# Multi-head stage of a four-layer graph network: rounding, row test, residual and output moved between engines

**Profiler page.** How to read it: one execution, slowest core, us unless ns; L and a number is a source line. 1 busy time by engine, 2 the same in 40 slices (tenths; PEclk the granted TensorE clock), 3 DMA queues, 4 the chain that set the end, 5 groups by cost and what they waited for, 6 DMA issues and landing times. The chain is left out here.

```text
span 3235.8 us, 66893 instructions
## 1 busy us (share of the span) xinstructions
PE 2945.2 (91%) x21760; PEld 2838.8 (88%) x21760; DVE 2753.8 (85%) x6342; ACT 1838.6 (57%) x4723; POOL 1312.6 (41%) x1282
## 2 busy tenths in 40 slices
PE   8999999999979999999899968999999978988886
PEld 8999999999979899899899868888888868877885
DVE  6878787777768888888888878999999979999998
ACT  4444444444445566556565556777777755555555
POOL 1333232323225445544544532333333325555555
PEclk9999999999989999999999989999999989999999
DMA  3111101010120110010011011111111111111111
GB/s 124 40 39 35 43 26 50 28 50 28 46 77 24 34 34 23 24 44 23 24 34 32 23 43 53 45 37 42 45 36 43 45 40 46 57 52 50 57 55 42
DMA packets 124127, 136.98 MB, mean 42 GB/s; under 512 B 8098, under 2 KB 124066, under 8 KB 124068
## 3 DMA queue, kind: packets, MB, share of 16 engines
q1 hardware_dynamic: 124068, 136.23, 13.5%
HBM read 81.67 MB, written 54.53 MB: 42 GB/s over the span
## 5 line engine op out<-in xcount | busy, mean ns | idle before, releaser
L147 PE MATMUL g_pj<-g_w_hi,g_h_hi 128*128 128x384 f32 x2112 | 735.5, 348 | 16.9 <-DVE g_v_f L1139 14.2
L147 PE MATMUL g_pj<-g_w_hi,g_h_lo 128*128 128x384 f32 x2112 | 712.9, 338 | 0.0
L147 PE MATMUL g_pj<-g_w_lo,g_h_hi 128*128 128x384 f32 x2112 | 485.1, 338 | 0.0
L147 PEld LDWEIGHTS g_pj<-g_w_hi,g_h_hi 128*128 128x128 f32 x2112 | 397.6, 188 | 30.2 <-DVE g_v_f L1139 27.1
L147 PEld LDWEIGHTS g_pj<-g_w_hi,g_h_lo 128*128 128x128 f32 x2112 | 397.9, 188 | 0.0
L147 PEld LDWEIGHTS g_pj<-g_w_lo,g_h_hi 128*128 128x128 f32 x2112 | 379.6, 188 | 0.0
L1507 POOL TENSOR_TENSOR mh_a_s<-mh_e_s,mh_rd 128x512 f32<-128x512 f32 x192 | 194.5, 1040 | 422.9 <-DVE mh_rd L1657 422.9
L996 ACT ACTIVATE g_v_hi<-g_v_f 128x384 fp32r<-128x384 f32 x384 | 196.9, 522 | 271.4 <-DVE g_v_f L1139 270.9
L939 POOL TENSOR_TENSOR g_own<-g_vself,g_bself 128x384 f32<-128x384 f32 x192 | 244.2, 1275 | 260.6 <-ACT g_vself L1006 260.6
L1144 DVE TENSOR_TENSOR g_v_lo<-g_v_f,g_v_hi 128x384 fp32r<-128x384 f32 x384 | 325.7, 865 | 7.7 <-ACT g_v_hi L996 6.4
L1565 ACT ACTIVATE mh_e_s<-mh_a_s,mh_nb 128x128 f32<-128x128 f32 x768 | 297.4, 397 | 7.9 <-DVE mh_nb L1639 7.9
(11 more groups left out here) (193 smaller groups left out, 8501.0 us busy)
## 6 DMA issues: line engine op xcount, KB each, us to landing
x<-o SPq DMA_DIRECT2D x96, 384.0 KB, 2.7
xin<-x SPq DMA_DIRECT2D x96, 384.0 KB, 3.5
xin<-in_x SPq DMA_DIRECT2D x32, 384.0 KB, 3.6
out_x<-o SPq DMA_DIRECT2D x32, 384.0 KB, 2.8
adjin<-in_adj SPq DMA_DIRECT2D x64, 128.0 KB, 3.2
adjin<-adj_t SPq DMA_DIRECT2D x64, 128.0 KB, 3.1
adj_t<-g_adj_t SPq DMA_DIRECT2D x32, 128.0 KB, 2.3
raw<-in_L_gnn_W_left SPq DMA_DIRECT2D x3, 576.0 KB, 4.8
```

What stands on the lines that cost most here:

```text
L147: last = pe.matmul(out, a, b, start=(first and i == 0), stop=(close and i == len(products) - 1))
```

**Timings so far.**

- median of 3 runs: 3232.73 us (3231.74 to 3233.54)
- span of the profiled execution: 3235.8 us
- PE (TensorE matmul): 2945.2 us, 91%
- DVE (VectorE): 2753.8 us, 85%
- ACT (ScalarE): 1838.6 us, 57%
- POOL (GpSimd): 1312.6 us, 41%

**Task.**

```python
def _L2_gnn_ref(x, encoding_bias, Wq, Wk, Wv, bv, Wo, bo):      # NUM_HEADS = 12, HEAD = 32
    q = (x @ Wq.T).reshape(B, N, NUM_HEADS, HEAD)
    k = (x @ Wk.T).reshape(B, N, NUM_HEADS, HEAD)
    v = (x @ Wv.T + bv).reshape(B, N, NUM_HEADS, HEAD)
    a = jnp.einsum('bnhd,bmhd->bhnm', q, k) * SCALE + encoding_bias[:, None, :, :]
    pad_mask = jnp.all(a == 0, axis=-1)
    a = jnp.where(pad_mask[..., None], -jnp.inf, a)
    a = jax.nn.softmax(a, axis=-1)
    a = jnp.nan_to_num(a)
    o = jnp.einsum('bhnm,bmhd->bnhd', a, v).reshape(B, N, HIDDEN)
    return o @ Wo.T + bo
...
x = _layernorm(x + _L2_gnn_ref(x, adj, ...), axis=-1)
```

**Patch.**

- The rounded input h_hi is written by ScalarE straight from PSUM, and VectorE takes the rest h_lo from PSUM too; the intermediate copy h_f and VectorE's cast are gone. The transposes of a visit's second element wait for the first element's h_lo.
- All-zero rows are found in another way: GpSimd adds the two halves of each score row, VectorE takes the minimum of the 64 pair sums and then the smaller of it and the negated maximum. A row is dropped unless that is below zero. The negated maximum is written by the reduction itself.
- The residual sum of the next input (keep_x) runs on GpSimd.
- The norm's variance step (out_variance) and the output run on ScalarE; VectorE makes the shift for it (out_shift). y and ymv have two buffers.

Declarations and the closing `last()` functions are cut.

```diff
--- before.py
+++ after.py
@@ -1507,26 +1503,48 @@
                     pool.tensor_tensor(a_s[b][:, heads], e_s[b][:, heads],
                                        rd[b][:, heads].unsqueeze(2).broadcast_to([P, HJ, S]), ALU.mult).then_inc(p_ready, 1)
 
+            def halve(b, v):
+
+                pool.wait_ge(a_ready, R * (GB * v + b + 1))
+                pool.tensor_tensor(a_half[b][:], a_s[b][:, :, 0:S // 2], a_s[b][:, :, S // 2:S],
+                                   ALU.add).then_inc(half_ready, 1)
+
+            def keep_x(it, p, v):
+                pool.wait_ge(x_loaded[p], base + 16 * it + 16)
+                pool.wait_ge(tp_ready, GB * (v + 1))
+                after(pool, wo_taken, GB * (v - 1))
+                pool.tensor_tensor(xres[p][:], xin[p][:], bo_row[:].unsqueeze(1).broadcast_to([P, GB, H]),
+                                   ALU.add).then_inc(xin_free[p], 1)
+
             def out_norm(v):
                 pool.wait_ge(yv_ready, v + 1)
+                after(pool, ynm_ready, v)
                 pool.tensor_tensor(yr[:], yv[:], mhalf_c[:], ALU.pow).then_inc(yr_ready, 1)
 
             def half(it, k, has_prev, has_next):
                 v = n * it + k
+                ni, np_ = next_of(it, k)
                 if has_prev:
                     normalise(0, v - 1)
                 if not first(it):
                     out_norm(v - 2)
                 if has_prev:
+                    halve(1, v - 1)
                     normalise(1, v - 1)
+                halve(0, v)
+                if has_next:
+                    keep_x(ni, np_, v + 1)
 
...
@@ -1538,9 +1556,9 @@
 
             def open_visit(b, v, k):
                 act.wait_ge(tp_ready, GB * v + b + 1)
-                after(act, h_ready, GB * (v - 1) + b + 1)
-                act.activation(h_f[:, :, b, :], a_bank(5 + 2 * b, k)[:, 0:H].rearrange("p (c s) -> p c s", c=KC),
-                               ACT.Copy).then_inc(f_ready, 1)
+                after(act, v_done, GB * v)
+                act.activation(h_hi[:, :, b, :], a_bank(5 + 2 * b, k)[:, 0:H].rearrange("p (c s) -> p c s", c=KC),
+                               ACT.Copy).then_inc(hh_ready, 1)
 
             def take_qk(c, k, v):
                 act.wait_ge(qk_done, KC * v + c + 1)
@@ -1565,8 +1583,22 @@
                     act.activation(e_s[b][:, h], a_s[b][:, h], ACT.Exp, bias=nb[b][:, h:h + 1],
                                    accum_out=esum[b][:, h:h + 1]).then_inc(e_ready, 1)
 
+            def out_variance(k, v):
+                act.wait_ge(ymv_ready, GB * (v + 1))
+                after(act, yr_ready, v)
+                act.activation(yv[:].unsqueeze(2), ymv[k][:, :, 1:2], ACT.Copy, bias=1e-5).then_inc(yv_ready, 1)
+
+            def output(it, p):
+                act.wait_ge(ynm_ready, 2 * it + p + 1)
+                act.wait_ge(stored[p], base + 16 * it + 16)
+                for b in range(GB):
+                    i = act.activation(o[p][:, b], y[p][:, b], ACT.Identity, scale=yr[:, b:b + 1], bias=ynm[:, b:b + 1])
+                i.then_inc(o_ready, 1)
+
             def half(it, k, has_prev, has_next):
                 v = n * it + k
+                if not first(it):
+                    out_variance(k, v - 2)
                 take_qk(0, k, v)
                 take_qk(1, k, v)
                 if has_prev:
@@ -1581,6 +1613,8 @@
                     take_e(1, (0, 1, 2), v - 1)
                 if has_next:
                     open_visit(0, v + 1, k)
+                if not first(it):
+                    output(it - 1, k)
                 exps(0, 0, v)
                 if has_prev:
                     take_o(1, k, v - 1)
@@ -1595,9 +1629,13 @@
                 take_e(0, (0, 1, 2), v)
                 exps(1, 1, v)
                 exps(2, 1, v)
+                out_variance(0, v - 1)
                 take_o(0, 0, v)
                 take_e(1, (0, 1, 2), v)
+                output(NIT - 1, 0)
                 take_o(1, 0, v)
+                out_variance(1, v)
+                output(NIT - 1, 1)
 
             for b in range(GB):
                 open_visit(b, 0, -1)
@@ -1607,18 +1645,10 @@
         @block.vector
         def _(dve):
 
-            def open_visit(b, v):
-                dve.wait_ge(f_ready, GB * v + b + 1)
-                dve.tensor_copy(h_hi[:, :, b], h_f[:, :, b]).then_inc(hh_ready, 1)
+            def open_visit(b, v, k):
                 dve.wait_ge(hh_ready, GB * v + b + 1)
-                dve.tensor_tensor(h_lo[:, :, b], h_f[:, :, b], h_hi[:, :, b].bitcast(F32), ALU.subtract).then_inc(h_ready, 1)
-
-            def keep_x(it, p, v):
-
-                dve.wait_ge(x_loaded[p], base + 16 * it + 16)
-                dve.wait_ge(tp_ready, GB * (v + 1))
-                dve.tensor_tensor(xres[p][:], xin[p][:], bo_row[:].unsqueeze(1).broadcast_to([P, GB, H]),
-                                  ALU.add).then_inc(xin_free[p], 1)
+                dve.tensor_tensor(h_lo[:, :, b], a_bank(5 + 2 * b, k)[:, 0:H].rearrange("p (c s) -> p c s", c=KC),
+                                  h_hi[:, :, b].bitcast(F32), ALU.subtract).then_inc(h_ready, 1)
 
             def take_v(b, p, v):
                 dve.wait_ge(v_done, GB * v + b + 1)
@@ -1634,27 +1664,24 @@
 
             def find_max(b, v):
                 dve.wait_ge(a_ready, R * (GB * v + b + 1))
-                dve.tensor_reduce(mx[b][:], a_s[b][:], AX_X, ALU.max).then_inc(mx_ready, 1)
-                dve.wait_ge(mx_ready, GB * v + b + 1)
-                dve.tensor_scalar(nb[b][:], mx[b][:], -1.0, None, ALU.mult).then_inc(nb_ready, 1)
+                dve.tensor_reduce(nb[b][:], a_s[b][:], AX_X, ALU.max, negate=True).then_inc(nb_ready, 1)
 
             def find_pads(b, v):
+
                 u = GB * v + b
-                dve.tensor_reduce(mn[b][:], a_s[b][:], AX_X, ALU.min).then_inc(mn_ready, 1)
+                dve.wait_ge(half_ready, u + 1)
+                dve.tensor_reduce(mn[b][:], a_half[b][:], AX_X, ALU.min).then_inc(mn_ready, 1)
                 dve.wait_ge(mn_ready, u + 1)
-                dve.tensor_scalar(zero[b][:], mn[b][:], 0.0, None, ALU.is_equal).then_inc(zero_ready, 1)
-                dve.wait_ge(zero_ready, u + 1)
-                dve.scalar_tensor_tensor(pad[b][:], mx[b][:], 0.0, zero[b][:], ALU.is_equal, ALU.mult).then_inc(pad_ready, 1)
-                dve.wait_ge(pad_ready, u + 1)
-                dve.tensor_scalar(keep[b][:], pad[b][:], -1.0, 1.0, ALU.mult, ALU.add).then_inc(keep_ready, 1)
+                dve.wait_ge(nb_ready, u + 1)
+                dve.tensor_tensor(low[b][:], nb[b][:], mn[b][:], ALU.min).then_inc(low_ready, 1)
 
             def sums(b, v):
                 u = GB * v + b
                 dve.wait_ge(e_ready, HEADS * (u + 1))
                 dve.reciprocal(rec[:], esum[b][:]).then_inc(rec_ready, 1)
                 dve.wait_ge(rec_ready, u + 1)
-                dve.wait_ge(keep_ready, u + 1)
-                dve.tensor_tensor(rd[b][:], rec[:], keep[b][:], ALU.mult).then_inc(rd_ready, 1)
+                dve.wait_ge(low_ready, u + 1)
+                dve.scalar_tensor_tensor(rd[b][:], low[b][:], 0.0, rec[:], ALU.is_lt, ALU.mult).then_inc(rd_ready, 1)
 
             def take_o(b, k, v):
@@ -1665,27 +1692,23 @@
                 u = GB * v + b
                 dve.wait_ge(wo_done, u + 1)
                 dve.wait_ge(xin_free[p], it + 1)
-                dve.tensor_tensor(y[:, b], a_bank(4 + 4 * b, k)[:, 0:H], xres[p][:, b], ALU.add).then_inc(wo_taken, 1)
-
-            def out_stats(b, v):
+                after(dve, o_ready, 2 * it + p - 1)
+                dve.tensor_tensor(y[p][:, b], a_bank(4 + 4 * b, k)[:, 0:H], xres[p][:, b], ALU.add).then_inc(wo_taken, 1)
+
+            def out_stats(b, p, v):
                 u = GB * v + b
                 dve.wait_ge(wo_taken, u + 1)
-                dve.bn_stats(ystats[:, b], y[:, b]).then_inc(yst_ready, 1)
+                dve.bn_stats(ystats[:, b], y[p][:, b]).then_inc(yst_ready, 1)
                 dve.wait_ge(yst_ready, u + 1)
                 dve.sem_inc(dve_gate, 1)
-                dve.bn_aggr(ymv[:, b], ystats[:, b]).then_inc(ymv_ready, 1)
-
-            def variance(v):
-                dve.wait_ge(ymv_ready, GB * (v + 1))
-                dve.tensor_scalar(yv[:].unsqueeze(2), ymv[:, :, 1:2], 1e-5, None, ALU.add).then_inc(yv_ready, 1)
-
-            def output(it, p):
+                dve.bn_aggr(ymv[p][:, b], ystats[:, b]).then_inc(ymv_ready, 1)
+
+            def out_shift(it, p):
                 g = 2 * it + p
                 dve.wait_ge(yr_ready, g + 1)
-                dve.wait_ge(stored[p], base + 16 * it + 16)
-                for b in range(GB):
-                    i = dve.tensor_scalar(o[p][:, b], y[:, b], ymv[:, b, 0:1], yr[:, b:b + 1], ALU.subtract, ALU.mult)
-                i.then_inc(o_ready, 1)
+                after(dve, o_ready, g)
+                dve.scalar_tensor_tensor(ynm[:].unsqueeze(2), ymv[p][:, :, 0:1], -1.0, yr[:].unsqueeze(2), ALU.mult,
```

(61 more changed lines are left out.)

**Estimate beforehand.** ScalarE's visit was the bound: 15.7 us busy, 1.15 added work, 5.7 new wait, 2.95 idle, 1.2 V projection, 0.3 shift, together 27.0 us; 4.95 more over 30 visits, +149 us, gave 3381 us, range 3325 to 3420.

**Outcome.** The edit cost 5.5% of the run time.

| | before | after |
|---|---|---|
| median | 3232.4 us | 3409.24 us (3405.92 to 3417.03) |
| span of the profiled execution | 3235.8 us | 3404.6 us |
| ratio | | 1.0549 (95% interval 1.0536 to 1.0562) |

The change made the kernel slower by 177 us. The first `y` of the multi-head stage starts at 1969.7 us before and at 1965.3 after, the last at 2661.6 and at 2828.3: of the 177 us, (2828.3 - 1965.3) - (2661.6 - 1969.7) = 171 us lie in this stage.

The account below looks back on a forecast made before the run.

Parts of the forecast that it names:

- the time taken off VectorE does not set the period: Multi-head stage: work moved off VectorE, busy 113.16 of 120 us before, was not expected to set the period afterwards.
- ScalarE's new wait for the aggregation, 5.7 us: Head of ScalarE's visit: the moved variance step waits for VectorE's last aggregation, ahead of both q/k copies; 5.7 us per visit.
- ScalarE's busy time, 16.85 us of a visit: ScalarE's visit in the multi-head stage: 15.7 us busy as before, plus 1.15 us for two output activations and the variance.
- The forecast's estimate for the output and the variance: Work added to ScalarE's visit: two output activations and the variance step, estimated at 1.15 us.
- the idle time kept, 2.95 us: ScalarE's visit: its earlier idle 2.95 us stays, and the rounding cast, waiting for the V projection, comes behind it.
- the sum of 27.0 us: ScalarE's whole visit, busy time plus waits: 27.0 us, 4.95 us more than before, over 30 of 32 visits.
- the other side: ScalarE never waits for the aggregation; TensorE's busy 20.5 us bounds the visit, about 3185 us; faster was given 0.12.

**Why the prediction was right, and where its sizes were off.**

The forecast was 3381 us, range 3325 to 3420, slower; 3409.24 us was measured. Its mechanism is what the runs show; its sum left out the lower TensorE clock that the new waits brought.

**The main cause.** The change lets engines wait for each other in a ring at the border of two visits. ScalarE, which makes the variance step first, stood about 5.5 us in each visit for VectorE's aggregation before it copied q/k; VectorE had waited for ScalarE's last exponential. In the kernel before, with this one step moved to the head of ScalarE's visit and nothing else changed, the time rose by 109 us (ratio 1.0335). Taking the wait out of the changed kernel gave back only 22 us, since a second chain lay beside it, over GpSimd's residual sum; with both out 63 us came back. Further edits, each on top of the ones before it, gave back the rest of the 177 us: 62 us when ScalarE's rounding no longer waited for the V projection and its output no longer stood ahead of the exponentials, and 45 us when VectorE's small shift step no longer stood ahead of the attention residual (its collisions with GpSimd and the clock are in this). With all of this rearranged the kernel took 3241.82 us, 7 us more than before. Each of these amounts has in it what the TensorE clock gave back with the wait; the two were not measured apart.

**Step: the time taken off VectorE does not set the period.** Right. VectorE was busy for 94% of the stage before (113.16 of 120 us), which reads like the bound, but with 28 us of each 120 taken off and the long new waits taken out nothing was gained. TensorE's 111.74 of 120 us, plus a wait of about 1.5 us in each visit for ScalarE's and VectorE's split of the attention output, make the whole visit of 22.1 us by themselves.

**Step: ScalarE's new wait for the aggregation, 5.7 us.** Right: 5.5 us on average (148.2 us in 27 waits). The chain behind it, from VectorE's reciprocal to the end of its aggregation, kept its length, 5.4 us for 5.55.

**Step: ScalarE's busy time, 16.85 us of a visit.** Right in sum: a visit read in the trace took 28.37 us (from the aggregation at 2201.58 to that at 2229.95), less 5.56, 4.63, 0.26 and 1.13 us of idle time, which leaves 16.8. The forecast's estimate for the output and the variance in it, 1.15 us, was a little small: they took 1.29 and 0.20 us.

**Step: the idle time kept, 2.95 us, and with it the sum of 27.0 us.** This is the term that was too small, and only where the TensorE clock fell. It is ScalarE's wait for TensorE's transposes. Of 29 visits of the changed kernel 10 ran at the full clock where it matters: the wait was 3.1 to 3.2 us in them, and the visit 26.8 to 26.9 us, so the sum fits. In 10 others TensorE's granted clock was 0.54 to 0.82 in the 3.7 us ahead of that copy, in which it makes the output projection, and the wait was 3.7 to 5.0 us. In the last 9 it ran the last q/k projection at 0.63, and ScalarE waited 1.0 us for it, which the sum doesn't have at all. The mean of the 29 is 27.7 us. The forecast took TensorE's durations at the clock of before (1.00 in each of four stretches from 2060 to 2540 us) and allowed nothing for a clock that falls once TensorE waits. The 0.7 us over 30 visits make about 22 of the 28 us by which the forecast was too low, an estimate from these lengths; the other 6 lie outside the stage (171 of the 177 us lie in it).

**Step not seen: GpSimd's residual sum.** It was put into GpSimd's list behind a wait for VectorE's `y` and ahead of the normalisation, which it held back by 2.4 us (it started at 2227.64, its factor was ready at 2225.19). In the changed kernel that wait is hidden by ScalarE's: with the sum alone moved to a later place the time stayed (ratio 1.0551 against 1.0549). So the forecast came out right without it, which is luck in part: whoever had mended only the variance step, as the forecast suggests, would still have been 155 us above the time before.

**Step: the other side, that VectorE runs so far ahead that ScalarE never waits, and TensorE's busy 20.5 us then bound the visit.** VectorE could not run ahead: its reciprocal waits for ScalarE's exponentials at the start of the chain (1.38 us in one visit), so a faster VectorE just waits there. The bound was too low as well: in the rearranged kernel, where ScalarE doesn't wait for the aggregation, the visit took 22.2 us, as TensorE still waits 1.5 us in each for the split of the attention output.

Open: how the 62 us split between the second buffer of the rounded input and the place of the output. The 7 us that stay in the rearranged kernel were not tested; its visit is 22.23 us long against 22.09, and TensorE has a new wait of 0.3 us in it, for the rest `h_lo`.

**What to carry to other kernels.**

Before an instruction is moved to another engine, look up in the timeline when its input is ready and what that engine does at that moment: in a list that is worked off in order, a step of 0.2 us that waits 5.6 us holds back all behind it. Allow for the TensorE clock too: 19 of 29 visits, those in which it fell, were 1.0 to 1.8 us longer than the others. Put such a step where its input has been ready for some time (with the output in ScalarE's idle time and the shift step ahead of the sums the visit took 22.2 us, 0.1 more than before), and look for a second chain before you expect to win back the first. A busy share of 94% does not prove that an engine is the bound, if its neighbour is at 93% and waits once in each visit.

**What the runs showed of the hardware.**

**A tiny VectorE step that meets GpSimd.** Minimum, median and longest ns of the shift step over the whole run, first in the changed kernel, then in the kernel with the variance step, the residual sum, the rounding and the output moved, but the shift still ahead of the attention residual:

```profile
L1710 DVE SCALAR_TENSOR_TENSOR mh_ynm<-mh_ymv,mh_yr x32: 154/161/163, 1986.7 to 2830.8; 128x2 f32<-128x2 f32 x32
```

```profile
L1705 DVE SCALAR_TENSOR_TENSOR mh_ynm<-mh_ymv,mh_yr x32: 153/161/1025, 1984.2 to 2708.6; 128x2 f32<-128x2 f32 x32
```

It took about 1.02 us where one GpSimd multiply of 128x512 (1.04 us) had just begun, and 0.16 us elsewhere. The Trainium skill, SBUF — State Buffer, section "Who interferes with whom", says that a VectorE instruction with two inputs in SBUF contends with a GpSimd instruction that reads SBUF, that the ports which the two share are an exclusive lock, and that the order of issue decides who blocks. This trace agrees: GpSimd had begun 0.03 us before the step of 1.02 us. In the kernel with the variance step back on VectorE and the residual sum still early, the variance step itself was longer too, though it has one input: 0.53 us, for 0.17 elsewhere, where it began during GpSimd's third multiply, and it ended with that multiply (2227.98 and 2227.96). The reductions of VectorE, which have one input as well, kept their length beside GpSimd's added work: the maximum took 1754 ns after and 1753 before. In the kernel before, GpSimd's power step was the one that lost: it began at 2203.45, 0.05 us after VectorE's residual sum of 0.96 us, and took 1.46 us; in the changed kernel it took 0.70 us.

**The TensorE clock falls in kernels where TensorE waits more.** In the kernel with the shift step still ahead of the residual, 5.3 us behind a wait of 2.64 us ran at a granted clock of 0.50, the lower level of 1.2 GHz, and the same stretch one visit later, behind a wait of 1.72 us, at 1.00, which is 2.4 GHz. The length of the last wait does not decide alone: in the kernel with the variance step back on VectorE the first matmul of an output projection took 0.69 us, as at the lower level, after a wait of 1.68 us, and in the changed kernel 0.45 us after the same wait. In the changed kernel the clock fell in the q/k projections as well, to 0.63, behind a wait of 0.53 us, while it was 1.00 behind one of 0.52 us in another visit. With the waits taken out and the shift step early it was 1.00 in each of the four stretches from 2060 to 2540 us, as in the kernel before.
